# Convolution stage: the sums over frames kept by accumulating transfers instead of VectorE and GpSimd additions

## The reference, cut to what the change touches

The second layer picks one token for every (query, frame) pair, runs a 7-tap depthwise convolution over the 32 frames (26 output frames), normalizes each result over 512 channels, applies a leaky ReLU, and averages the 26 frames. Shapes: 8 samples, 1024 tokens, 512 channels, float32.

## Time and profile before

| | before |
|---|---|
| time, median of 3 runs | 5533.29 us (5523.43 to 5538.05) |
| profiled execution: time, span | 5535.87 us, 5534.1 us |
| PE busy | 4918.6 us (89% of the span) |
| DVE busy | 4475.2 us (81%) |
| ACT busy | 3606.5 us (65%) |
| POOL busy | 2436.8 us (44%) |
| mean DMA rate | 124 GB/s |

### The profile page before, as it was taken

One profiled execution on the slowest core, in us unless ns is written; L12 is line 12 of the kernel. 1 busy time (PEld: TensorE's weight loads), 2 busy tenths in 40 slices (PEclk: granted clock), 3 DMA queues, 4 the chain that ended last, 5 costly groups with the idle time before them and its releaser, 6 DMA issues. The chain is left out here.

```text
span 5534.1 us, 75548 instructions
## 1 busy us (share of the span) xinstructions
PE 4918.6 (89%) x23936; PEld 3698.1 (67%) x23936; DVE 4475.2 (81%) x7803; ACT 3606.5 (65%) x7666; POOL 2436.8 (44%) x1540
## 2 busy tenths in 40 slices
PE   7999899999999996767777779898989989998987
PEld 6888788888888884555555545555555555555655
DVE  4333588888888885677767789999999999999998
ACT  3333577777777773333222258888888888788877
POOL 1000000000000002343344358888888888879897
PEclk9999999999999998888888889999999999999999
DMA  5665433333333332233222234444444444444443
GB/s 188 208 213 196 129 91 92 92 92 91 88 89 86 90 92 93 95 105 104 91 91 91 91 122 135 139 142 139 145 143 139 146 136 150 132 145 136 147 133 121
DMA packets 471612, 684.72 MB, mean 124 GB/s; under 512 B 99889, under 2 KB 230961, under 8 KB 471218
## 3 DMA queue, kind: packets, MB, share of 16 engines
q1 hardware_dynamic: 471218, 679.89, 39.5%
HBM read 478.43 MB, written 201.33 MB: 123 GB/s over the span
## 5 line engine op out<-in xcount | busy, mean ns | idle before, releaser
L1616 PE MATMUL p_bank<-p_g_h,p_win 128*128 128x512 f32 (+1 forms) x3328 | 1453.9, 437 | 152.3 <-POOL p_g_l L1344 77.7
L1616 PE MATMUL p_bank<-p_g_l,p_win 128*128 128x512 f32 (+1 forms) x3328 | 1347.3, 405 | 0.0
L1354 POOL TENSOR_TENSOR p_total<-p_total,p_bent 128x512 f32<-128x512 f32 x800 | 1127.8, 1420 | 246.5 <-ACT p_bent L1420 246.5
L1616 PEld LDWEIGHTS p_bank<-p_g_h,p_win 128*128 128x128 f32 (+1 forms) x3328 | 649.3, 195 | 520.8 <-issue 263.1
L605 DVE TENSOR_REDUCE p_nmax<-p_score 128x1 f32<-128x1024 f32 x512 | 627.2, 1225 | 165.8 <-PE p_score L484 165.7
L572 ACT ACTIVATE p_e_h<-p_turned 128x512 fp32r<-128x512 f32 x1024 | 556.7, 597 | 290.2 <-PE p_turned L496 290.0
L1344 POOL TENSOR_TENSOR p_g_l<-p_full,p_g_h 128x512 fp32r<-128x512 f32 (+1 forms) x416 | 688.1, 1654 | 102.0 <-ACT p_g_h L1387 87.6
L1616 PEld LDWEIGHTS p_bank<-p_g_l,p_win 128*128 128x128 f32 (+1 forms) x3328 | 653.7, 196 | 106.8
L855 POOL MEMSET p_ident<- 128x128 f32 x1 | 0.2, 205 | 1525.6 <-POOLq L362 1525.6
L612 DVE TENSOR_TENSOR p_e_l<-p_turned,p_e_h 128x512 fp32r<-128x512 f32 x1024 | 656.0, 682 | 11.1 <-ACT p_e_h L572 2.1
L562 ACT ACTIVATE p_expd<-p_score,p_nmax 128x1024 f32<-128x1024 f32 x512 | 574.3, 1122 | 11.0 <-DVE p_nmax L605 11.0
(11 more groups left out here) (196 smaller groups left out, 8501.8 us busy)
## 6 DMA issues: line engine op xcount, KB each, us to landing
p_win<-chosen SPq DMA_DIRECT2D x416, 256.0 KB, 2.8
p_win<-chosen SPq DMA_DIRECT2D x416, 192.0 KB, 3.1
p_f_win<-feat_rows SPq DMA_DIRECT2D x208, 256.0 KB, 3.7
p_f_win<-feat_rows SPq DMA_DIRECT2D x208, 192.0 KB, 4.1
p_x_tok<-in_x SPq DMA_DIRECT2D x16, 2048.0 KB, 10.8
qk_hi<-p_qk_out SPq DMA_DIRECT2D x64, 512.0 KB, 2.7
qk_lo<-p_qk_out SPq DMA_DIRECT2D x64, 512.0 KB, 3.6
v_split<-p_v_out SPq DMA_DIRECT2D x64, 512.0 KB, 3.2
```

The costliest lines, as they stand in the source:

```text
L1354: pool.tensor_tensor(row, row, bent[:, g, j - 1, :], ALU.add).then_inc(pool_added, 1)
L1616: ins = pe.matmul(bank[:, g, j, :], win[rows, v % 2, c, t * P:(t + 1) * P], gg[rows, v % 2, c, :], start=c == 0 and part == 0, stop=c == 1 ...
```

```diff
-    BY_DVE, BY_POOL = (0, 3), (1, 2)
-        bent = sb("bent", [P, 2, 2, C])
+        bent = sb("bent", [P, 2, BANKS, C])
-        dve_added = sem("dve_added")
-        pool_added = sem("pool_added")
+        summed = [sem("summed0"), sem("summed1")]
-        def adds_until(v):
-            return 4 * (v - v // TO)
+        def sums_until(v):
+            return 16 * (v - v // TO)
 # GpSimd
-            def add(v, g, j):
+            def add(v, g):
                 if v % TO == 0:
                     return
-                row = total[:, v // TO % 2, g * BANKS + j, :]
-                pool.wait_ge(bent_done, NT * v + BENT_AT[g, j])
-                if v % TO > 1:
-                    pool.wait_ge(pool_added, adds_until(v - 1) - 4 + POOL_AT[g, j])
-                pool.tensor_tensor(row, row, bent[:, g, j - 1, :], ALU.add).then_inc(pool_added, 1)
+                pool.wait_ge(bent_done, NT * v + BANKS * g + BANKS)
+                if sums_until(v - 1) > 0:
+                    pool.wait_ge(summed[g], sums_until(v - 1))
+                pool.dma_start(total[:, v // TO % 2, g * BANKS:(g + 1) * BANKS, :], bent[:, g], accum_op=ALU.add
+                               ).then_inc(summed[g], 16)
...
             for v in range(STEPS):
-                add(v, 0, 1)
+                add(v, 0)
                 if v + 2 < STEPS:
                     low(v + 2, v % 2, 0)
-                add(v, 0, 2)
-                add(v, 1, 2)
+                add(v, 1)
                 if v + 2 < STEPS:
                     low(v + 2, v % 2, 1)
-                add(v, 1, 1)
 # ScalarE, bend(v, g, j)
-                elif j in BY_DVE:
-                    to = bank[:, g, j, :]
                 else:
-                    to = bent[:, g, j - 1, :]
-                    if adds_until(v - 1) > 0:
-                        act.wait_ge(pool_added, adds_until(v - 1) - 4 + POOL_AT[g, j])
+                    to = bent[:, g, j, :]
+                    if sums_until(v - 1) > 0:
+                        act.wait_ge(summed[g], sums_until(v - 1))
 # VectorE: add() and its four calls a step are gone
-                dve.tensor_tensor(row, row, bank[:, g, j, :], ALU.add).then_inc(dve_added, 1)
 # TensorE, wait_for_bank(v, g, j)
-                if v >= 0 and j in BY_DVE and v % TO > 0:
-                    pe.wait_ge(dve_added, adds_until(v) - 4 + DVE_AT[g, j])
-                elif v >= 0:
+                if v >= 0:
                     pe.wait_ge(bent_done, NT * v + BENT_AT[g, j])
```

More of the change, by code:

```diff
@@ L1183, in convolution_phase @@
     BENT_AT = {(0, 0): 1, (0, 3): 2, (0, 1): 3, (0, 2): 4, (1, 2): 5, (1, 1): 6, (1, 0): 7, (1, 3): 8}
-    DVE_AT = {(0, 0): 1, (0, 3): 2, (1, 0): 3, (1, 3): 4}
-    POOL_AT = {(0, 1): 1, (0, 2): 2, (1, 2): 3, (1, 1): 4}
     with ExitStack() as ctx:
@@ L1345, in low @@
                                    ALU.subtract).then_inc(low_done, 1)
-            def add(v, g, j):
+            def add(v, g):
                 if v % TO == 0:
                     return
-                row = total[:, v // TO % 2, g * BANKS + j, :]
-                pool.wait_ge(bent_done, NT * v + BENT_AT[g, j])
-                if v % TO > 1:
-                    pool.wait_ge(pool_added, adds_until(v - 1) - 4 + POOL_AT[g, j])
-                pool.tensor_tensor(row, row, bent[:, g, j - 1, :], ALU.add).then_inc(pool_added, 1)
+                pool.wait_ge(bent_done, NT * v + BANKS * g + BANKS)
[3 more added lines that the diff above has]
+                               ).then_inc(summed[g], 16)
             def finish(b, t):
-                pool.wait_ge(dve_added, adds_until(b * TO + TO - 1))
-                pool.wait_ge(pool_added, adds_until(b * TO + TO - 1))
+                pool.wait_ge(summed[t // BANKS], sums_until(b * TO + TO - 1))
                 if NT * b + t > 1:
@@ L1558, in _ @@
                 variance(v, 0, 2, 2)
-                if v > 0:
-                    add(v - 1, 1, 0)
-                    add(v - 1, 1, 3)
                 if v + 2 < STEPS:
@@ L1567, in _ @@
                 stats(v, 1, 0)
-                add(v, 0, 0)
                 variance(v, 1, 0, 4)
                 variance(v, 1, 2, 3)
-                add(v, 0, 3)
                 if v + 2 < STEPS:
@@ L1576, in _ @@
             inverse(STEPS - 1, 1)
-            for j in BY_DVE:
-                add(STEPS - 1, 1, j)
-            dve.wait_ge(pool_added, 4 * (TO - 1) * B)
+            for g in range(2):
+                dve.wait_ge(summed[g], sums_until(STEPS - 1))
             for t in range(NT):
-                dve.wait_ge(dve_added, 4 * (TO - 1) * B)
                 dve.tensor_tensor(total[:, 1, t, :], total[:, 1, t, :], gain[:], ALU.mult).then_inc(gained, 1)
```

## The result

| | before | after |
|---|---|---|
| time, median | 5534.68 us (4 runs, 5523.43 to 5538.05) | 6283.76 us (4 runs, 6280.0 to 6286.31) |
| ratio | | 1.1357, 95% interval 1.1337 to 1.1377 |
| profiled span | 5534.1 us | 6284.1 us |

The kernel is 13.6% slower. The parts of the page of the changed kernel: busy time, slices of the span, DMA queues (packets, MB, share of 16 engines' span), and the chain that ended last.

The account below looks back on a forecast made before the run. The prediction took ScalarE's wait for each quad's adding transfer as the bound: 5.96 + 9.1 = 15.0 us a step, 4.6 us more over 200 steps, 920 us more, 6450 us in all, range 5750 to 7200 us.

Parts of the forecast that it names:

- the limit it named: In the convolution, ScalarE waiting for a quad's adding transfer to land before bending that quad again; step 15.0 us.
- forecast step of 15.0 us: Convolution step after the change: about 5.96 us of bends plus 9.1 us until the transfer lands, 4.6 us more.
- the plain price: Case of convolution transfers landing at near a non-adding transfer's cost: step about 11.5 us, time about 5750 us.
- the sum: Total over the convolution's accumulating steps: 200 of 208 steps, 4.6 us each, 920 us more, giving 6450 us.
- quiet step of 10.4 us: Steady convolution step before the change, from quad 0's first bend at 4003.18 to the next at 4013.58 us.
- What the freed engines are worth: Four additions a step off VectorE and four off GpSimd: convolution step from 10.4 to about 9.5 us, TensorE's own work.
- The loop: In the convolution, quad 0's bends, then its transfer's landing, before ScalarE may bend it again; step about 15.0 us.
- 13 to 19 us of DMA time a step: Throughput check in the convolution: 4.7 us a step now plus two transfers of 4 to 7 us each; agrees roughly.
- The two terms of the loop: In a convolution step: quad 0's bends, 5.96 us, and its transfer until landed, 8.6 us plus about 0.5 us.
- The price of adding: Convolution transfers that add read both operands for each write: estimated twice a plain 4.3 us landing, 8.6 us.
- The 4.3 us that the prediction started from: Time a plain 1,024 KB transfer already takes to land before the change, doubled to estimate an adding one.
- The strongest counter-case: Adding transfer lands within the convolution's free 4.4 us gap: about 0.7 us less a step, 5390 us; chance of faster 0.07.

## Why the prediction was right in size and direction, and wrong in the limit it named

The main cause: the accumulating transfers fill the DMA engines. Each moves 1,024 KB, and its packets take 5.14 us of all 16 engines (its packet time). Two of them and the 4.8 us of loads that a step already had make 15.1 us of DMA work a step. The step became 14.9 us in the stretch from 4500 to 5000 us (14.5 over the whole convolution) where it had been 10.9, and the DMA share there rose from 0.44 to 1.03, which by itself gives 15.4 us of DMA work a step. With the transfers carrying half the bytes the DMA work of a step was 10.3 us and the time 5496.9 us; with plain writes of the same bytes, which overwrite instead of adding, it was 11.1 us and 5614.6 us; with the transfers left out it was 5.0 us and 5314.4 us.

**The time.** Forecast were 6450 us and a range of 5750 to 7200 us; measured were 6283.76 us. The difference of 752 us to the kernel before on the chip of these runs (5531.6 us) splits, by the runs and in this order, into 217 us gained by freeing the engines (5531.6 to 5314.4 us with the transfers left out), 300 us lost to moving the tiles and waiting for them (5314.4 to 5614.6 us with plain writes) and 669 us lost to the adding (5614.6 to 6283.8 us). The forecast step of 15.0 us was near the measured one, and so was the 11.5 us for a transfer at the plain price (11.4 us with plain writes), the first by two errors that cancelled (below). The times came out lower than forecast, 6283.8 against 6450 us and 5614.6 against 5750 us, mainly because the sum counted the loss from a quiet step of 10.4 us and not from the mean of 10.9; over 200 steps these 0.5 us are 100 us.

**What the freed engines are worth.** The prediction let the step fall from 10.4 us to TensorE's 9.5 us, and the time to about 5390 us, if the transfers cost nothing. Without transfers it was 5314.4 us, a step of 9.9 against 10.9 us in the same window. The mechanism was right: TensorE was then busy 477 of 500 us. The gain was undersized at 140 us, first by a slip: from 10.4 to 9.5 us is 0.9 us, and the sum took 0.7. With 0.9 it would have been 180 us; measured were 1.0 us a step and 217 us.

**The loop, the step that failed.** The prediction put the cost down to latency: the bends of a quad take 5.96 us, then 9.1 us pass until the transfer lands, and ScalarE waits for it before it bends that quad again. This wait is in the trace of the changed kernel (124.9 of 500 us), but it is not what sets the time. With a second set of bent tiles, used in turn by step, the wait of ScalarE was gone from the stretch looked at and the time was 6340.1 us, no better than 6283.8. In its place VectorE waited for feature loads, up to 22.7 us at a time. The prediction had the true limit in hand, 13 to 19 us of DMA time a step, and used it only to confirm the loop.

**The two terms of the loop.** Both were wrong, and the errors nearly cancelled, which is luck. The 5.96 us came from a misread row: the two bends from 4007.86 to 4009.14 us in the trace before the change are those of quad 1, and the four of quad 0 took 3.7 us (4003.18 to 4006.88 us). In the changed kernel they took 3.6 us (4621.84 to 4625.44 us). The transfer took 11.2 us to land, not 9.1; with the other loads cut to 16 rows it took 8.4 us, so part of the 11.2 us was the other traffic. So 3.6 + 11.2 = 14.8 us stood where 5.96 + 9.1, about 15.0 us, had been forecast. With the row read rightly the same sum is 3.7 + 9.1 = 12.8 us, 480 us more over 200 steps, and the forecast about 6010 us. That the real loop came out near the DMA engines' own 15.1 us fits the main cause: the fuller the engines were, the later a transfer landed.

**The price of adding.** The estimate, twice a plain transfer, since two operands are read for each write, was near: packet time was 5.14 us adding and 2.99 us plain, a factor of 1.72. For single packets of 8 KB it was 628 against 331 ns in the median and 628 against 307 ns at the shortest, 1.9 and 2.0. By time to landing it was 11.2 against 7.1 us, 1.6. The Trainium skill, "Collectives: The Full Stack", section "The bandwidth ceiling: the fold count and why AG ≠ RS ≠ AR", says the same of reductions between cores: a reduction is slower than a copy "because the add needs two source reads", which halves its rate. The factor here agrees in kind: about two for single packets, somewhat less for whole transfers. The Trainium skill, "DMA: Bandwidth & Descriptors", section "Anatomy of one DMA — SWDGE (gpsimd) path", fits a transfer by 2.0 us and bytes over 436 GB/s, which by an estimate from it makes 4.4 us for 1,024 KB. Of the 400 plain transfers that GpSimd issued the quickest landed in 4.5 us and agrees, while the median was 7.1 us with the engines full; the quickest adding transfer took 7.0 us and does not follow that fit. The 4.3 us that the prediction started from were those of a store on SyncE's queue and not of a transfer issued by GpSimd.

**The strongest counter-case.** The prediction's way to a faster kernel was an adding transfer that lands within a gap of 4.4 us in which ScalarE does not need the buffer. The gap was 6.7 us by the same rows (4006.88 to 4013.58 us). The quickest of the 400 in the changed kernel took 7.0 us and the median 11.2 us, so none landed in time. A fast landing alone would not have helped either while the engines' total stayed at 15 us a step: with the second set of bent tiles ScalarE no longer waited for a landing, and the time did not fall.

**TensorE's clock.** It fell from 0.98 to 0.81 of full speed in the convolution, and its matmuls with `g_h` went from 437 to 499 ns. TensorE waited for banks at the time and was busy only 399 of 500 us, or 11.9 us of the step of 14.9 against 9.9 of 10.9 before, so it was not full even at that clock. With the transfers left out it was busy 477 us and the clock 1.00. The lower clock came together with the waits; its own share of the time was not tried.

## What to carry to other kernels

Before work is moved from an engine to the DMA queues, add up what the DMA engines do in that stage: here 0.44 of a step of 10.9 us (4.8 us) was taken, and two adding transfers of 5.14 us of packet time each could not fit into what was left. Price such a transfer by its bytes and by whether it adds (5.14 against 2.99 us for 1,024 KB). When the chain of waits names a transfer, read the DMA share of the stage first: at 1.03 here, a second buffer only moved the wait to the next queue, and fewer bytes or a cheaper kind of transfer helped.

## What the runs showed of the hardware

- An accumulating transfer from SBUF to SBUF of 1,024 KB takes 5.10 to 5.29 us of packet time on the 16 engines, about 204 GB/s (1.049 MB over 5.14 us); a plain one takes 2.99 us, about 351 GB/s; an accumulating one of 512 KB takes 2.80 us, with the same number of packets. An accumulating packet of 8 KB takes 628 ns in the median in the changed kernel, one of 4 KB 328 ns, and a plain one of 8 KB 331 ns.
- GpSimd's issue of an accumulating transfer took 0.87 us (median), and of a plain one 0.57 us. It was no limit: in the changed kernel GpSimd was busy 167 of 500 us.
- With the DMA engines full, the feature and window loads suffered more than the transfers. With two sets of bent tiles the 192 KB window loads took 19.1 us to land (3.1 us before the change), and a 1,024 KB adding transfer 12.0 us (8.4 us with the loads cut to 16 rows and one set).
